# Turning normalised attention output back with two full-width transposes instead of four half-width ones

## The chip, the cores and the metric

The kernel runs on one core of a Trainium2 chip. The metric is device time in microseconds (us) of one execution; the median of three runs is given. Engines are named as in the profile: PE is TensorE (PEld its weight loads), DVE is VectorE, ACT is ScalarE, POOL is GpSimd, SP is SyncE, which issues all DMAs here.

## What is computed

The input is 4 images of 64 channels, 128 x 128 pixels. The reference, cut to what matters here:

```
t   = layernorm(x) as tokens (16384 per image, 64 channels)
h   = t @ w_embed                                   # 128 channels
qkv = layernorm(h) @ w_qkv
x1  = windowed attention of channels 0..63,  windows of 128 rows x 4 columns, + 3x3 depthwise conv of v
x2  = windowed attention of channels 64..127, windows of 4 rows x 128 columns, + 3x3 depthwise conv of v
h   = h + concat(x1, x2) @ w_proj + b_proj
h   = h + gelu(layernorm(h) @ w_fc1) @ w_fc2
x   = x + h @ w_out
out = x + top-2-of-8 experts(layernorm over the last axis of x)
```

In each attention window (512 tokens, 4 heads of 16 channels) the output is softmax(q k) v + conv(v). The change touches how this output is put into the layout of channels on partitions.

## The kernel before, in words

For each of the 4 images the program runs three stages, with all engines meeting at the end of each: embedding, attention, and projection with MLP. A last stage does the experts for all images. Every engine has its own instruction list, written out by hand; semaphores tie the lists together.

The attention stage handles 64 windows per image (32 of each shape), so 256 in all. It is software-pipelined: `pipeline` calls `slot` for every engine once per window step, and a slot works on up to six windows at once. `t.P` is the window whose queries and keys are projected, `t.L` the one whose values are made, `t.M` the one whose score maxima are found, `t.R` the one whose maxima are turned, `t.T` the one whose softmax and value sums run, and `t.F` the one that is finished. On PE a slot has four groups g = 0..3. Each group issues:

- `scores` (L582): two pairs of 128x512 score tiles in transposed form for window T, into the two banks `ST[0]` and `ST[1]`. Each waits until ACT has taken the exponential (L835) of the tile two before it.
- `values` (L592): four matmuls that sum probabilities times values into bank `O`.
- `scores_for_max` (L570): four 64-row matmuls for window M into four banks; they wait until DVE has reduced (`tile_max`, L1007) all tiles of the group before.
- one of the side jobs, all of which share the one PSUM bank `X`: `project_qk` (L602) and `turn_max` (L622) at g = 0, `project_v` (L611) and `turn_v` (L629, two 128x128 transposes) at g = 1, `turn_out` (L638) and `turn_back` (L645) at g = 2.

Window F is finished so. ACT copies `O` to `o_sb` (L848). `turn_out` makes four transposes of 128 tokens each, so that tokens lie on partitions and `X` holds 4 chunks of 128 columns. DVE takes the reciprocal of the sum column (L1014) and multiplies (L1016) into `on_sb`, a tile of 128 tokens x 4 chunks x 64 channels. `turn_back` transposes each chunk back: four transposes of 128 tokens x 64 channels, each of which puts 64 channels x 128 tokens into partitions 0 to 63 of `X`. DVE's `add_conv` (L1025) then adds the convolution result `cv_out` in two instructions of 64 partitions x 256 tokens, and writes into `att`. `cv_out` holds the first 256 tokens of a window on partitions 0 to 63 and the last 256 on partitions 64 to 127. The semaphore of `add_conv` (`s_att`) frees `X` for the next slot's `project_qk`. On DVE the order in a slot is `tile_max` 0, `tile_max` 1, `normalise`, `tile_max` 2, `add_conv`, `tile_max` 3, then two small instructions (L1042, L1044) on the maxima.

POOL does the convolution and splits queries and keys; SP moves them into place with 16 DMAs per slot (L431), and the maxima with 2 (L440).

Of the kernel before, what the change touches and what calls it, by code (L numbers as in the profile page):

```python
# [11 lines left out]
P = 128  # L12
# [3 lines left out]
HB = C // 2  # L16
# [6 lines left out]
KC = WT // P  # L23
# [96 lines left out]
def build(nc, x, w_embed, g1, b1, w_qkv, conv_w0, conv_b0, conv_w1, conv_b1, w_proj, b_proj, g2, b2,  # L120
# [7 lines left out]
    with ExitStack() as ctx:  # L128
        def sb(name, shape, dt=F32):
            return ctx.enter_context(nc.sbuf_tensor(name, shape, dt))  # L130
# [10 lines left out]
        o_sb = sb("o_sb", [P, WT])  # L141
# [8 lines left out]
        ident = sb("ident", [P, P])  # L150
# [12 lines left out]
        on_sb = sb("on_sb", [P, KC, HB])  # L163
# [51 lines left out]
        SM, ST, O, X = [ps[:, 0:2, :], ps[:, 2:4, :]], bank[4:6], bank[6], bank[7]  # L215
# [75 lines left out]
        def settle(eng):  # L291

            eng.sem_inc(s_settled, 1)
# [49 lines left out]
        def att_view(win, a):  # L343

            rows = att[HB * win.branch:HB * win.branch + HB, :]
            if win.branch == 0:
                return rows.rearrange("p (h m c) -> p h m c", m=NW, c=SS)[:, 64 * a:64 * a + 64, win.w, :]
            return rows[:, win.w * WT:win.w * WT + WT].rearrange("p (y c) -> p y c", y=SS)[:, :, 64 * a:64 * a + 64]

        def grid(ap, win):  # L350

            if win.branch == 0:
                return ap.rearrange("p (y c) -> p y c", c=SS)
            return ap.rearrange("p (y c) -> p y c", y=SS)
# [160 lines left out]
        def _(pe):  # L515
# [3 lines left out]
            for b in range(B):  # L519
# [27 lines left out]
                if b == 0:  # L547
                    pe.wait_ge(s_w, DMA * n_weights)
                    pe.wait_ge(a_nm, NP + 3)
                    for f in range(NF):  # L550
                        mm = pe.transpose(bank[0][:, P * f:P * f + P], fc2[:, f, :], ident[:, :])
# [80 lines left out]
                def turn_out(t):  # L632
                    pe.wait_ge(s_oev, t.nF + 2)
                    pe.wait_ge(s_vke, t.nL + (2 if t.L else 1))
                    pe.wait_ge(s_mxe, t.nR + (2 if t.R else 1))
                    pe.wait_ge(s_att, t.nF + 4)
                    for c in range(KC):
                        mm = pe.transpose(X[:, P * c:P * c + P], o_sb[:, P * c:P * c + P], ident[:, :])  # L638
                    mm.then_inc(s_ot, 1)

                def turn_back(t):
                    pe.wait_ge(s_on, t.nF + 2)
                    settle(pe)
                    for c in range(KC):
                        mm = pe.transpose(X[0:HB, P * c:P * c + P], on_sb[:, c, :], ident[:, :])  # L645
                    mm.then_inc(s_bt, 1)

                def slot(t):
                    for g in range(KC):
                        if t.T:  # L650
                            scores(t, NH * g)
                            scores(t, NH * g + 1)
                        if g == 0 and t.P:
                            project_qk(t)
                        if g == 2 and t.F:
                            turn_out(t)
                        if g == 0 and t.F:
                            values(t.F, t.nF, KC - 1)
                        if g > 0 and t.T:
                            values(t.T, t.nT, g - 1)  # L660
                        if g == 1 and t.L:
                            project_v(t)
                        if t.T:
                            scores(t, NH * g + 2)
                            scores(t, NH * g + 3)
                        if t.M:
                            scores_for_max(t, g)
                        if g == 0 and t.R:
                            turn_max(t)
                        if g == 1 and t.L:  # L670
                            turn_v(t)
                        if g == 2 and t.F:
                            turn_back(t)
# [263 lines left out]
        def _(dve):  # L937
# [24 lines left out]
            for b in range(B):  # L962
# [58 lines left out]
                def add_conv(t):  # L1021
                    dve.wait_ge(s_bt, t.nF + 2)
                    dve.wait_ge(s_cv, t.nF + 2)
                    for a in range(2):
                        ins = dve.tensor_tensor(  # L1025
                            att_view(t.F, a),
                            grid(X[0:HB, 256 * a:256 * a + 256], t.F),
                            grid(cv_out[HB * a:HB * a + HB, t.F.v, :], t.F), ALU.add)
                    ins.then_inc(s_att, 1)

                def slot(t):
                    for g in range(KC):
                        if t.M:
                            tile_max(t, g)
                        if g == 1 and t.F:
                            normalise(t)
                        if g == 2 and t.F:
                            add_conv(t)
                    if t.M:
                        m = mx[:, t.M.q % 2]  # L1040
                        dve.wait_ge(s_red, U // 2 * (t.nM + 1) + 1)
                        dve.tensor_scalar(mxh[:, :, :], m[:, :, 0, :], 1 / MAXUNIT, None, ALU.mult).then_inc(s_mh, 1)  # L1042
                        dve.wait_ge(s_mh, t.nM + 1)
                        dve.scalar_tensor_tensor(out=m[:, :, 1, :], in0=mxh[:, :, :], scalar=-MAXUNIT, in1=m[:, :, 0, :],  # L1044
                                                 op0=ALU.mult, op1=ALU.add).then_inc(s_mxs, 1)
# [335 lines left out]
```

## Time and profile before

| | |
|---|---|
| median of 3 runs | 6199.36 us (6198.18 to 6200.91) |
| profiled execution, its own time | 6204.01 us |
| its span, first to last instruction | 6202.2 us |
| mean granted TensorE clock | 0.94 of full speed |
| busy over the span | PE 91%, DVE 71%, ACT 60%, POOL 60% |
| attention stage, first to last `turn_back`, image 0 | 180.5 us to 1060 us |

Busy shares are averages over stages with different limits; the stage that the change touches has to be read by itself. In the timeline a merged row gives the start in us, the length from the first start to the last end in us, the engine, the line, the operation, its tiles and how many instructions are merged; in brackets stands the idle time of that engine before it and who ended it. Matmuls overlap each other in these rows, since each has a fixed latency, so what one costs PE is the distance between starts, not its length.

### The profile page before, as it was taken

The numbers are of one execution on the slowest core, as the hardware profiler recorded it, in microseconds if no ns is written. First come the engines' busy times: TensorE is split into PE (matmuls) and PEld (weight loads), VectorE is DVE, ScalarE is ACT, GpSimd is POOL, SyncE is SP. The second block draws the span as 40 slices with busy tenths as digits, with TensorE's granted clock in tenths as the row PEclk, the third lists the DMA queues.
The fourth block names the chain that finished last, engine by engine and source line by source line (L and its number), as shares of the span: only waits on it lengthen the run. The fifth ranks groups of instructions, "written<-read, shape, count | busy, mean of one in ns | idle before, by whom it ended". The sixth has DMA issues, their size and how long they took to land. (4 is left out here: it accounts for less than half of the span.)

```text
span 6202.2 us, 104638 instructions
## 1 busy us (share of the span) xinstructions
PE 5643.7 (91%) x28078; PEld 1982.7 (32%) x28078; DVE 4382.2 (71%) x9473; ACT 3749.7 (60%) x8085; POOL 3693.0 (60%) x6554
## 2 busy tenths in 40 slices
PE   4999998986999998967999998959999989898988
PEld 3222222432222223442222223432222224344443
DVE  6777886556777885567778874467778865476776
ACT  4777776335777774355777773357777753355554
POOL 5777775126777773147777771157777741266666
PEclk6999999987999999978999999969999999888998
DMA  2111111121111111121111111121111111111111
GB/s 67 40 39 39 39 39 39 46 57 43 39 39 39 39 39 41 46 62 37 39 39 39 39 35 46 39 64 39 39 39 39 39 36 47 42 41 41 45 44 31
DMA packets 330193, 262.25 MB, mean 42 GB/s; under 512 B 89744, under 2 KB 288208, under 8 KB 329680
## 3 DMA queue, kind: packets, MB, share of 16 engines
q1 hardware_dynamic: 329680, 256.35, 18.0%
q8 instruction: 207, 3.39, 0.2%
q14 instruction: 306, 2.51, 0.1%
HBM read 69.39 MB, written 50.33 MB: 19 GB/s over the span
## 5 line engine op out<-in xcount | busy, mean ns | idle before, releaser
L1007 DVE TENSOR_REDUCE mx<-ps 128x2 f32<-128x1024 f32 x2048 | 2414.2, 1221 | 736.9 <-PE ps L570 731.4
L835 ACT ACTIVATE work<-ps 128x512 f32<-128x512 f32 x4096 | 2227.6, 599 | 722.0 <-PE ps L582 688.5
L582 PE MATMUL ps<-work 98*128 98x512 f16 (+1 forms) x4096 | 1346.6, 385 | 32.3 <-ACT work L835 7.9
L1306 POOL TENSOR_TENSOR cv_acc<-cv_acc,cv_tmp 128x192 f32<-128x192 f32 (+1 forms) x1792 | 1126.6, 629 | 0.0
L592 PE MATMUL ps<-work,vaug 128*20 128x512 f32 x8192 | 1080.6, 599 | 36.4 <-ACT work L835 3.8
L1300 POOL TENSOR_SCALAR cv_tmp<-vT,cw 128x192 f32<-128x192 f32 (+1 forms) x2048 | 893.2, 439 | 323.2 <-POOL cv_acc L1306 323.2
L877 ACT ACTIVATE work<-ps,cols 128x512 f32<-128x512 f32 x512 | 351.8, 687 | 757.3 <-PE ps L688 753.7
L570 PE MATMUL ps<-work 64*128 64x512 f16 x4096 | 633.8, 388 | 116.2 <-DMA work<-parts 79.5
L582 PEld LDWEIGHTS ps<-work 98*128 98x128 f16 (+1 forms) x4096 | 335.3, 97 | 1182.8 <-ACT work L835 737.2
L1212 POOL TENSOR_TENSOR lnr<-mv,konst 128x4 f32<-128x4 f32 (+1 forms) x224 | 45.4, 203 | 1061.2 <-DVE mv L959 1061.2
L748 PE MATMUL ps<-work,att 128*128 128x512 f32 x1024 | 541.4, 672 | 7.4 <-DVE imgT L1177 7.4
L891 ACT ACTIVATE imgT<-ps,work 128x128 f32<-128x128 f32 x1024 | 291.9, 368 | 328.8 <-PE ps L748 328.8
L688 PE MATMUL ps<-imgT 128*128 128x512 f32 x1024 | 483.0, 594 | 3.6 <-DVE imgT L1071 3.6
L1294 POOL TENSOR_SCALAR cv_acc<-vT,cw,cb 128x256 f32<-128x256 f32 x256 | 140.5, 549 | 554.3 <-ACT vT L859 554.3
L954 DVE BATCH_NORM_STATS2 stat<-ps 128x6 f32<-128x128 f32 x1024 | 220.4, 284 | 145.3 <-PE ps L721 129.7
L1269 POOL TENSOR_TENSOR parts<-qk_sb,parts 128x512 f16<-128x512 f32 x256 | 296.2, 1157 | 20.5
L602 PE MATMUL ps<-imgT,wqk 128*128 128x512 f32 x512 | 291.3, 652 | 7.5 <-ACTq L298 4.7
L1177 DVE SCALAR_TENSOR_TENSOR work<-ps,work 128x128 f32<-128x128 f32 x512 | 176.0, 344 | 172.2 <-PE ps L748 146.5
L1214 POOL TENSOR_TENSOR lnr<-lnr,konst 128x4 f32<-128x4 f32 (+1 forms) x224 | 286.3, 1278 | 17.6
L570 PEld LDWEIGHTS ps<-work 64*128 64x128 f16 x4096 | 117.7, 94 | 546.9 <-issue 339.9
L592 PEld LDWEIGHTS ps<-work,vaug 128*20 128x20 f32 x8192 | 147.6, 97 | 439.0 <-ACT work L835 230.1
L748 PEld LDWEIGHTS ps<-work,att 128*128 128x128 f32 x1024 | 197.3, 206 | 263.5 <-issue 212.4
(130 smaller groups left out, 6892.2 us busy)
## 6 DMA issues: line engine op xcount, KB each, us to landing
work<-parts SPq DMA_DIRECT2D x4096, 32.0 KB, 2.0
work<-in_x SPq DMA_DIRECT2D x128, 128.0 KB, 2.8
xn_scratch<-work SPq DMA_DIRECT2D x128, 128.0 KB, 2.4
imgT<-xn_scratch SPq DMA_DIRECT2D x128, 128.0 KB, 2.7
imgT<-in_x SPq DMA_DIRECT2D x128, 128.0 KB, 2.7
x_scratch<-imgT SPq DMA_DIRECT2D x128, 128.0 KB, 2.3
att<-x_scratch SPq DMA_DIRECT2D x32, 512.0 KB, 4.3
out<-work SPq DMA_DIRECT2D x32, 512.0 KB, 3.2
```

Source lines behind the costliest of these rows:

```text
L570: mm = pe.matmul(SM[p][:, odd, :], qcat[lo:lo + PAIRS, t.M.q, head(j), P * i:P * i + P], kcat[lo:lo + PAIRS, t.M.q, head(j), :], start=Tru ...
L582: pe.matmul(ST[u % 2], kcat[0:depth_of(j), t.T.q, head(j), P * i:P * i + P], qcat[0:depth_of(j), t.T.q, head(j), :], start=True, stop=True ...
L592: mm = pe.matmul(O[32 * j:32 * j + VW, :], vaug[:, win.v, 2 * (g % 2) + g // 2, j, :], probs[:, (NH * g + j) % 8, :], start=(g == 0), stop ...
L688: pe.matmul(CF[f % 2], fc1[:, P * f:P * f + P], c_mT[:, M.k % 2, :], start=True, stop=True) \
L748: mm = pe.matmul(DY[t % 2][:, h, :], d_xT[:, cur.k, t, :], d_ew[:, 4 * h:4 * h + 4, :].rearrange("p e n -> p (e n)"), start=True, stop=True)
L835: act.activation(probs[:, u % 8, :], ST[u % 2], ACT.Exp).then_inc(s_exp, 1)
L877: act.activation(c_g[:, M.k % 4, f, :], CF[f % 2], ACT.Gelu, bias=BF1[f]).then_inc(c_gl, 1)
L891: a = act.activation(d_scaled[:, e, t % 4, :], DY[t % 2][:, e // 4, P * (e % 4):P * (e % 4) + P], ACT.Copy, scale=d_gate[:, cur.k % 2, t, ...
L1007: dve.tensor_reduce(mx[:, t.M.q % 2, :, 0, 2 * g + p], SM[p], AX.X, ALU.max, negate=True) \
L1269: pool.tensor_tensor(part[:, 1, :], qk_sb[:, :], part[:, 0, :], ALU.subtract).then_inc(s_lo, 1)
L1300: pool.tensor_scalar(tmp[n % 2][cut], src, wgt, 0.0, ALU.mult, ALU.add).then_inc(s_cvc, 1)
L1306: pool.tensor_tensor(acc[cut], acc[cut], tmp[(n - 1) % 2][cut], ALU.add).then_inc(s_cvc, 1)
```

## The change

`turn_out` puts its four chunks into `X` in the order 0, 2, 1, 3, so that after `normalise` (not changed) `on_sb` holds chunk 0 beside chunk 2, and chunk 1 beside chunk 3. `turn_back` transposes two neighbouring chunks at once: 128 tokens x (2 x 64 channels) gives 128 partitions x 128 tokens, the first chunk's channels on partitions 0 to 63 and the second's on 64 to 127. There are two such transposes instead of four. The result fills columns 0 to 255 of `X`, with the first 256 tokens on the lower and the last 256 on the upper partitions, and `add_conv` reads `X` at the same partitions as `cv_out`. Nothing else differs.

```diff
                     for c in range(KC):
-                        mm = pe.transpose(X[:, P * c:P * c + P], o_sb[:, P * c:P * c + P], ident[:, :])
+                        at = 2 * (c % 2) + c // 2
+                        mm = pe.transpose(X[:, P * at:P * at + P], o_sb[:, P * c:P * c + P], ident[:, :])
                     mm.then_inc(s_ot, 1)
 
                 def turn_back(t):
                     pe.wait_ge(s_on, t.nF + 2)
                     settle(pe)
-                    for c in range(KC):
-                        mm = pe.transpose(X[0:HB, P * c:P * c + P], on_sb[:, c, :], ident[:, :])
+                    for c in range(KC // 2):
+                        mm = pe.transpose(X[:, P * c:P * c + P],
+                                          on_sb[:, 2 * c:2 * c + 2, :].rearrange("p a x -> p (a x)"), ident[:, :])
                     mm.then_inc(s_bt, 1)
...
                     for a in range(2):
                         ins = dve.tensor_tensor(
                             att_view(t.F, a),
-                            grid(X[0:HB, 256 * a:256 * a + 256], t.F),
+                            grid(X[HB * a:HB * a + HB, 0:256], t.F),
                             grid(cv_out[HB * a:HB * a + HB, t.F.v, :], t.F), ALU.add)
                     ins.then_inc(s_att, 1)
```

On PE, the third group (g = 2) of an attention slot, from `turn_out` on, reads so before (a row is a line, an operation, output and input tile, the output's partitions x elements, and a count):

```order
L638 MATMUL ps<-ident,o_sb 128x128 x4
L592 MATMUL ps<-work,vaug 20x512 x4
L582 MATMUL ps<-work 128x512 x2
L570 MATMUL ps<-work 128x512 x4
L645 MATMUL ps<-ident,on_sb 64x128 x4
L582 MATMUL ps<-work 128x512 x2
L592 MATMUL ps<-work,vaug 20x512 x4
```

and with the change:

```order
L639 MATMUL ps<-ident,o_sb 128x128 x4
L592 MATMUL ps<-work,vaug 20x512 x4
L582 MATMUL ps<-work 128x512 x2
L570 MATMUL ps<-work 128x512 x4
L646 MATMUL ps<-ident,on_sb 128x128 x2
L582 MATMUL ps<-work 128x512 x2
L592 MATMUL ps<-work,vaug 20x512 x4
```

Four transposes of 64 output partitions become two of 128; no other instruction of PE appears, goes or changes place (from the second edit on, lines stand one or two further down).

On DVE, the same stretch of a slot before:

```order
L1014 RECIPROCAL rec<-ps 128x16
L1016 TENSOR_TENSOR on_sb<-ps,rec 128x256
L1007 TENSOR_REDUCE mx<-ps 128x2 x2
L1025 TENSOR_TENSOR att<-ps,cv_out 64x64x4 x2
L1007 TENSOR_REDUCE mx<-ps 128x2 x2
```

and with the change:

```order
L1016 RECIPROCAL rec<-ps 128x16
L1018 TENSOR_TENSOR on_sb<-ps,rec 128x256
L1009 TENSOR_REDUCE mx<-ps 128x2 x2
L1027 TENSOR_TENSOR att<-ps,cv_out 64x64x4 x2
L1009 TENSOR_REDUCE mx<-ps 128x2 x2
```

DVE's list is the same in order, count and shape; only the partitions that L1025 (now L1027) reads from `ps` are others.

## Rows read from the trace of the kernel before

**Rows 1.** Page, parts 1 and 2: PE busy and granted clock in 40 slices

```profile
PE 5643.7 (91%) x28078; PEld 1982.7 (32%) x28078; DVE 4382.2 (71%) x9473; ACT 3749.7 (60%) x8085; POOL 3693.0 (60%) x6554
...
PEclk6999999987999999978999999969999999888998
```

**Rows 2.** Windows, attention of image 0: length, PE, PEld, DVE, ACT, POOL, clock, DMA

```profile
180.00:620.00 440.00, 432.41 (x2531) 118.50 (x2531) 349.52 (x437) 323.31 (x659) 335.19 (x595) 1.00 0.19 39
```

**Rows 3.** Timeline, one attention slot around `turn_back` (the four transposes removed)

```profile
700.10 0.63 PE L638 MATMUL ps<-ident,o_sb 128*128 128x128 f32 x4
...
701.64 0.61 PE L582 MATMUL ps<-work 98*128 98x512 f16 x2
...
702.07 1.08 ACT L835 ACTIVATE work<-ps 128x512 f32<-128x512 f32 x2 [1.08 <-PE ps L582]
...
702.18 0.61 PE L570 MATMUL ps<-work 64*128 64x512 f16 x4
...
702.61 2.36 DVE L1007 TENSOR_REDUCE mx<-ps 128x2 f32<-128x1024 f32 x2 [0.69 <-PE ps L570]
...
702.72 0.62 PE L645 MATMUL ps<-ident,on_sb 128*64 128x128 f32 x4
...
703.18 0.60 PE L582 MATMUL ps<-work 98*128 98x512 f16 x2
703.66 1.08 ACT L835 ACTIVATE work<-ps 128x512 f32<-128x512 f32 x2 [0.51 <-PE ps L582]
...
705.00 0.85 DVE L1025 TENSOR_TENSOR att<-ps,cv_out 64x256 f32<-64x256 f32 x2
705.12 2.30 ACT L835 ACTIVATE work<-ps 128x512 f32<-128x512 f32 x4 [0.38 <-PE ps L582]
...
705.24 0.60 PE L570 MATMUL ps<-work 64*128 64x512 f16 x4
...
705.86 0.79 PE L582 MATMUL ps<-work 98*128 98x512 f16 x2
705.88 2.36 DVE L1007 TENSOR_REDUCE mx<-ps 128x2 f32<-128x1024 f32 x2
...
709.03 0.60 PE L570 MATMUL ps<-work 64*128 64x512 f16 x4
```

**Rows 4.** Timeline, `turn_v` (two 128-column transposes) in that slot, the next `turn_out`

```profile
713.25 0.44 PE L629 MATMUL ps<-ident,v_own 128*128 128x128 f32 x2
...
713.52 0.85 PE L582 MATMUL ps<-work 98*128 98x512 f16 x2
...
714.30 0.63 PE L638 MATMUL ps<-ident,o_sb 128*128 128x128 f32 x4
```

**Rows 5.** Timeline, a slot of the other window shape: `turn_v`, then `turn_back`

```profile
402.29 0.44 PE L629 MATMUL ps<-ident,vT 128*128 128x128 f32 x2
...
402.57 0.61 PE L582 MATMUL ps<-work 98*128 98x512 f16 x2
...
405.86 0.63 PE L645 MATMUL ps<-ident,on_sb 128*64 128x128 f32 x4
...
406.32 0.60 PE L582 MATMUL ps<-work 98*128 98x512 f16 x2
```

**Rows 6.** Lines L645 and L638: weight loads, ns min/median/max

```profile
L645 PEld LDWEIGHTS ps<-ident,on_sb x1024: 108/111/114, 180.5 to 5080.0; 128*64 128x64 f32 x171
...
L638 PEld LDWEIGHTS ps<-ident,o_sb x1024: 137/140/144, 177.8 to 5078.5; 128*128 128x128 f32 x171
```

**Rows 7.** Timeline, before the softmax starts: PE waiting for DVE alone

```profile
140.39 2.36 DVE L1007 TENSOR_REDUCE mx<-ps 128x2 f32<-128x1024 f32 x2 [0.79 <-PE ps L570]
142.80 0.13 PEld L570 LDWEIGHTS ps<-work 64*128 64x128 f16 x4 [2.93 <-DVE mx L1007]
142.80 1.04 PE L570 MATMUL ps<-work 64*128 64x512 f16 x4 [2.02 <-DVE mx L1007]
```

**Rows 8.** Line L1025, `add_conv` on DVE: ns min/median/max

```profile
L1025 DVE TENSOR_TENSOR att<-ps,cv_out x512: 406/417/419, 182.6 to 5080.8; 64x256 f32<-64x256 f32 x171
```

**Rows 9.** Waits of SP's queue: us in total, times, longest

```profile
SPq L293 <- POOL parts L1269: 538.5, 251, 18.3
```

## The prediction

> **What bounds the kernel now.** I read the page first. PE is busy for 91% of the span and no other engine for more than 71%; the granted clock is in its top tenth over most slices [rows 1]. Such a mean can hide the limit of the stage, so I cut out a stretch of attention with the windows view: in 440 us of it PE is busy for 432.4 us, 98%, at a granted clock of 1.00, against 349.5 us for DVE, 335.2 for POOL and 323.3 for ACT [rows 2]. Busy PE time counts overlapping matmuls, so I then went through one slot in the timeline. From one `turn_out` to the next a slot lasts 714.30 - 700.10 = 14.20 us [rows 3, 4]. Around `turn_back` PE's starts follow each other without a hole: L582 at 701.64, L570 at 702.18, L645 at 702.72, L582 at 703.18. ACT, on the other hand, sits idle for 1.08 us and for 0.51 us until PE has made scores, and DVE for 0.69 us until PE has run L570 [rows 3]. So in this place the other engines wait for PE, and what shortens PE's list there moves everything behind it forward.
>
> There are 1024 L645 transposes in the program, so 1024 / 4 = 256 calls of `turn_back` [rows 6], one in each slot that finishes a window.
>
> **What a `turn_back` costs.** What counts is the distance from its first start to the start of the next instruction: 703.18 - 702.72 = 0.46 us in one window shape, and 406.32 - 405.86 = 0.46 us in the other [rows 3, 5]. The 0.62 us of the merged row is longer, since it holds the last one's latency, under which the next matmul already runs.
>
> **What the new one costs.** The kernel already has the very sequence that the change makes, in the same surroundings: `turn_v` is two transposes with 128 weight columns, after L570 and before L582. From its first start to the next L582 it takes 713.52 - 713.25 = 0.27 us [rows 4] and 402.57 - 402.29 = 0.28 us [rows 5]. So the change saves 0.46 - 0.27 = 0.19 us in one shape and 0.18 us in the other, 0.185 us in the mean:
>
> 256 x 0.185 us = 47.4 us.
>
> The bounds: the four starts lie 0.46 / 4 = 0.115 us apart in the mean, so two fewer could save up to 0.23 us per slot (58.9 us) if the wider load cost nothing. From below, a wider load takes 140 ns where the narrow one takes 111 [rows 6]; if all of that, twice 29 ns, stood on PE's path, the saving would be 0.23 - 0.06 = 0.17 us (43.5 us). I take the `turn_v` distance, because it is the same operation with the same neighbours and includes such effects.
>
> **A rule against this change.** The narrow loads take 111 ns and the wide ones 140, 1.26 times as long for twice the columns [rows 6]. The Trainium skill (TensorE: Matmul & The Clock Gate, LDWEIGHTS) states that a weight load takes its number of columns divided by 1.2, in ns, whatever the rows: an estimate of 53 ns for 64 columns and 107 ns for 128. By that alone two wide loads cost as much as four narrow ones, and wherever transposes are held up by their loads the sum would be 0 instead of 47.4 us. The trace does not show the doubling in its load rows, and the `turn_v` distance speaks against it too; it stays a rival below.
>
> **The two edits without a term.** The new order in `turn_out` changes only which columns each transpose writes: same count, same shapes. `add_conv` keeps two instructions of 64 partitions x 256 elements. Before, they read `ps` from partitions 0 to 63 in both halves, beside `cv_out` from 0 to 63 or 64 to 127, and write `att` in either half by window shape; all 512 of them take 406 to 419 ns [rows 8]. Since differing partitions make no difference there, I cost the new reading at 0. Should it cost something, it is covered: see the rival on the slower side.
>
> **Whether the saving passes on.** PE reaches everything behind `turn_back` 0.185 us earlier. Three things could then hold it, and two are close.
> - DVE: the next L570 waits until `tile_max` 2 is done. DVE ends it at 702.61 + 2.36 = 704.97. Where PE waits for DVE alone, it starts 142.80 - (140.39 + 2.36) = 0.05 us after DVE's end [rows 7], here 705.02. PE gets there at 705.24 now [rows 3], and at 705.05 after the change. It fits by 0.03 us.
> - ACT: the second L582 behind `turn_back` needs the exponential that ends at 702.07 + 1.08 = 703.15. That matmul starts at about 703.18 + 0.60 - 0.385 (one L582's length, 0.60 being two of them merged) = 703.40 now, so at 703.21 after. The pair at 705.86 already takes 0.79 us instead of 0.60, since its second matmul waits for an exponential that ends at 705.12 + 2.30 / 2 = 706.27 [rows 3]; but that chain begins at PE's own scores behind `turn_back`, so it moves with them and gives nothing back.
> - SP and POOL: SP's queue waits 538.5 us in 251 slots for POOL's split, 2.1 us each [rows 9]; a slot 0.19 us shorter uses a tenth of it. `add_conv` ends at 705.85, ahead of everything that waits for `X`.
>
> The rest of the slot is unchanged. Outside attention nothing moves. The last window of each image has no other work beside it, and there DVE waits for the transposes themselves, so the four last calls save about the same.
>
> **The sum.** The profiled execution took 6204.0 us, so it becomes 6204.0 - 47.4 = 6156.6 us. It lay 4.65 us above the median of the runs, 6199.36 us; the median then becomes 6152 us, a saving of 0.76%. About 0.2%, 12 us, is what a measurement of this kernel can tell from no change.
>
> **Rivals.**
> - *A neighbour takes over (chance 0.07).* For it: the margins of DVE and ACT are 0.03 and 0.06 us, and every slot repeats them. Against: both are positive, and durations hardly vary. If the wait for DVE were 0.1 us longer than in the one place where it shows, the saving would shrink to 0.185 - 0.07 = 0.115 us, 29 us in all: 6170 us.
> - *The loads bound it (0.05).* Two wide transposes cost what four narrow ones did, 0.46 us. For it: the rule above, and that loads and transposes alternate here. Against: 0.27 us for `turn_v`. Time 6199 us, no change.
> - *More than the sum (0.04).* If dropping two removed the merged row's share, 2 x 0.62 / 4 = 0.31 us [rows 3], it would be 79 us: 6120 us. Against: part of that is latency under which the next matmul runs.
> - *Slower: `add_conv` becomes slow and DVE the limit (0.04).* The place is DVE between `tile_max` 2 and 3. If reading the upper partitions of `ps` while writing the lower ones of `att` doubled both instructions, 0.85 us more, `tile_max` 3 would end at 705.88 + 2.36 + 0.85 = 709.09 instead of 708.24. The next L570, due at 709.03 now and 708.85 after the change [rows 3], would start at 709.14, 0.11 us later than now: 256 x 0.11 = 28 us, so 6227 us. It decides from 0.55 us of growth on (PE begins to wait), and turns into a loss beyond 0.74 us. Against: the three partition pairings of before all take the same 0.42 us [rows 8].
>
> **How the numbers follow.** The forecast gets 0.80. Its own bounds are 43.5 and 58.9 us saved, 6140 to 6156 us, and phases shift against the clock's changes at the stage borders, for which I add the 5 us by which the profiled execution differs from the median: 6135 to 6161. For the range I keep 6138 at the low end and reach up to 6174, which takes in the rival of a neighbour; outside lie the rivals of the loads, of more than the sum, and the slower one, with the forecast's tails. Faster by over 0.2%: 0.80 + 0.07 + 0.04 = 0.91; within 0.2%: 0.05; slower: 0.04.
>
> **What the profile afterwards would show.** L645's count falls from 1024 to 512 as 128-column transposes, with loads of about 140 ns. The start-to-start distance to the next L582 is 0.27 to 0.28 us. A slot lasts about 14.01 us instead of 14.20. L570 behind it comes 2.87 us after the L570 ahead of it instead of 3.06; 2.84 us or more with waits on DVE named in the rows would show the first rival at its edge. `add_conv` stays at 0.42 us. I would be wrong if the distance stayed near 0.46 us, if the idle time of L570 for DVE or of L582 for ACT grew by some tenths of a us per slot, or if `add_conv` took over 0.7 us.

## The result and the profile after

The changed kernel takes 6148.73 us (median of 4 runs, 6141.56 to 6152.13), against 6200.14 us for the kernel before in its 4 runs; the ratio is 0.992, with a 95% interval of 0.9904 to 0.9935. The forecast was 6152 us. Run again later, unaltered (e8 below), the ratio was 0.9941 (0.9926 to 0.9956). The profiled execution took 6152.13 us, 51.9 us less than that of before.

The place itself, in the timeline of the changed kernel (same columns as before; L646 is `turn_back`, L639 `turn_out`, L1009 the reductions, L837 the exponentials, L1027 `add_conv`):

```profile
708.15 0.63 PE L639 MATMUL ps<-ident,o_sb 128*128 128x128 f32 x4
...
709.70 0.61 PE L582 MATMUL ps<-work 98*128 98x512 f16 x2
710.12 1.09 ACT L837 ACTIVATE work<-ps 128x512 f32<-128x512 f32 x2 [1.08 <-PE ps L582]
...
710.24 0.61 PE L570 MATMUL ps<-work 64*128 64x512 f16 x4
710.67 2.36 DVE L1009 TENSOR_REDUCE mx<-ps 128x2 f32<-128x1024 f32 x2 [0.69 <-PE ps L570]
...
710.77 0.44 PE L646 MATMUL ps<-ident,on_sb 128*128 128x128 f32 x2
...
711.05 0.61 PE L582 MATMUL ps<-work 98*128 98x512 f16 x2
...
711.53 1.08 ACT L837 ACTIVATE work<-ps 128x512 f32<-128x512 f32 x2 [0.32 <-PE ps L582]
...
713.11 0.60 PE L570 MATMUL ps<-work 64*128 64x512 f16 x4
```

`turn_back` takes PE 711.05 - 710.77 = 0.28 us to the next start instead of 0.46 [rows 3, 5]. ACT's idle time behind it shrinks from 0.51 to 0.32 us [rows 3], by just that. From one L570 to the next it is 713.11 - 710.24 = 2.87 us instead of 3.06.

The line view of `turn_back` and `add_conv` (ns min/median/max) shows half the count, the wider load, and a DVE instruction that hardly changed, 422 ns for 417 [rows 6, 8]:

```profile
L646 PEld LDWEIGHTS ps<-ident,on_sb x512: 137/140/143, 181.1 to 5036.9; 128*128 128x128 f32 x171
...
L1027 DVE TENSOR_TENSOR att<-ps,cv_out x512: 403/422/428, 183.3 to 5037.8; 64x256 f32<-64x256 f32 x171
```

Where did the 51.9 us come from? The distances between neighbouring `turn_out` starts, read off the timeline, settle the attention stage (medians): 14.09 us becomes 13.91 in the first window shape, 14.20 becomes 14.02 in the second, 0.18 us in each. But the last four distances of an image stay as they were: 13.43, 12.48, 12.15 and 7.73 us before, 13.42, 12.49, 12.15 and 7.72 after. From an image's first `turn_out` to its last it is 881.0 us before and 870.3 after. This is the line view of `turn_out` for image 0, before and after:

```profile
L638 PE MATMUL ps<-ident,o_sb x256: 272/273/328, 177.8 to 1058.8; 128*128 128x128 f32 x128
```

```profile
L639 PE MATMUL ps<-ident,o_sb x256: 272/273/328, 178.5 to 1048.8; 128*128 128x128 f32 x128
```

Over four images that makes 3523.9 - 3481.2 = 42.7 us. The last `turn_back` of an image lies behind these distances, and it gained too: `add_conv` there ends 2.86 us after the start of the last `turn_out` instead of 3.04, another 0.7 us over four images. A further 8.5 us lies in the experts stage, which the change does not touch: from its first to its last expert matmul 787.2 us before and 778.7 after. The experiments show that this stage varies by itself. Together the three make the 51.9 us.

The end of an image's attention shows why four slots give nothing. There no window's queries and keys are projected any more (no L602), PE's list is a microsecond shorter, and PE waits for others: in the first of the four slots at L570 for DVE, in the second at `turn_max` (L622) for DVE, and in the last two at the L582 behind `turn_back` for ACT. The timeline of the kernel before at these places, then that of the changed kernel:

```profile
1018.36 2.36 DVE L1007 TENSOR_REDUCE mx<-ps 128x2 f32<-128x1024 f32 x2
...
1020.87 0.61 PE L570 MATMUL ps<-work 64*128 64x512 f16 x4 [0.21 <-DVE mx L1007]
...
1035.06 0.28 PE L622 MATMUL ps<-ident,mx 128*32 128x128 f32 x1 [0.97 <-DVE mx L1044]
...
1041.10 0.88 PE L582 MATMUL ps<-work 98*128 98x512 f16 x2
```

```profile
1008.42 2.36 DVE L1009 TENSOR_REDUCE mx<-ps 128x2 f32<-128x1024 f32 x2
...
1010.92 0.61 PE L570 MATMUL ps<-work 64*128 64x512 f16 x4 [0.40 <-DVE mx L1009]
...
1025.10 0.28 PE L622 MATMUL ps<-ident,mx 128*32 128x128 f32 x1 [1.16 <-DVE mx L1046]
...
1031.14 0.88 PE L582 MATMUL ps<-work 98*128 98x512 f16 x2 [0.25 <-ACT work L837]
```

The 0.19 us that PE gained has become 0.19 us more of waiting for DVE in the first two. In the last two the idle time ahead of that L582, under 0.05 us before, has grown to 0.25 us, until ACT is done.

### The profile page after: what moved, and what is told of

The parts are those of the page before. It is cut to its first block and busy times, and to the rows that moved or that the text cites. A ratio compares the mean times of both kernels' runs of the same rounds, so it can differ in the third digit from the quotient of the medians.

```text
span 6150.3 us, 103614 instructions
## 1 busy us (share of the span) xinstructions
PE 5589.5 (91%) x27566; PEld 1930.8 (31%) x27566; DVE 4384.6 (71%) x9473; ACT 3753.2 (61%) x8085; POOL 3695.2 (60%) x6554
## 5 line engine op out<-in xcount | busy, mean ns | idle before, releaser
L1009 DVE TENSOR_REDUCE mx<-ps 128x2 f32<-128x1024 f32 x2048 | 2413.9, 1221 | 691.4 <-PE ps L570 682.3
L837 ACT ACTIVATE work<-ps 128x512 f32<-128x512 f32 x4096 | 2226.5, 598 | 677.9 <-PE ps L582 644.4
L582 PE MATMUL ps<-work 98*128 98x512 f16 (+1 forms) x4096 | 1348.7, 386 | 33.9 <-ACT work L837 9.9
L570 PE MATMUL ps<-work 64*128 64x512 f16 x4096 | 633.1, 388 | 118.2 <-DMA work<-parts 79.5
L582 PEld LDWEIGHTS ps<-work 98*128 98x128 f16 (+1 forms) x4096 | 336.1, 97 | 1228.3 <-ACT work L837 791.9
L602 PE MATMUL ps<-imgT,wqk 128*128 128x512 f32 x512 | 291.6, 653 | 7.5 <-ACTq L298 4.7
L570 PEld LDWEIGHTS ps<-work 64*128 64x128 f16 x4096 | 117.6, 94 | 549.5 <-issue 340.5
```

The costliest lines, as they stand in the source:

```text
L570: mm = pe.matmul(SM[p][:, odd, :], qcat[lo:lo + PAIRS, t.M.q, head(j), P * i:P * i + P], kcat[lo:lo + PAIRS, t.M.q, head(j), :], start=Tru ...
L582: pe.matmul(ST[u % 2], kcat[0:depth_of(j), t.T.q, head(j), P * i:P * i + P], qcat[0:depth_of(j), t.T.q, head(j), :], start=True, stop=True ...
L837: act.activation(probs[:, u % 8, :], ST[u % 2], ACT.Exp).then_inc(s_exp, 1)
L1009: dve.tensor_reduce(mx[:, t.M.q % 2, :, 0, 2 * g + p], SM[p], AX.X, ALU.max, negate=True) \
```

## The experiments

Slots are given as the median distance between `turn_out` starts, in the first and in the second window shape; "attention" is the sum over four images from first to last `turn_out`, "experts" the experts stage from its first to its last expert matmul. The results of e3 and e4 are incomplete, since half of each window's attention output is left out. e2 to e5 were executed once each.

| kernel | slot, us | attention, us | experts, us | profiled execution, us |
|---|---|---|---|---|
| before | 14.09 / 14.20 | 3523.9 | 787.2 | 6204.0 |
| changed | 13.91 / 14.02 | 3481.2 | 778.7 | 6152.1 |
| e1 order only | 14.09 / 14.21 | 3524.6 | 785.2 | 6202.7 |
| e2 four wide | 14.12 / 14.23 | 3531.6 | 773.1 | 6198.1 |
| e3 two narrow | 13.91 / 14.02 | 3481.8 | 781.8 | 6158.0 |
| e4 one wide | 13.91 / 14.02 | 3481.6 | 763.6 | 6138.9 |
| e5 DVE longer | 14.09 / 14.32 | 3541.3 | 766.8 | 6204.4 |
| e6 project_qk between | 13.75 / 13.89 | 3448.2 | 788.9 | 6130.0 |
| e7 turn_max too | 13.75 / 13.89 | 3448.1 | 758.2 | 6099.2 |
| e8 changed again | 13.91 / 14.02 | 3482.5 | 770.2 | 6147.7 |
| e9 turn_v too | 13.93 / 14.21 | 3507.9 | 773.1 | 6174.9 |
| e10 as e6 | 13.75 / 13.89 | 3449.1 | 767.4 | 6109.1 |

**e1, the order alone.** All edits but that of e9 are shown against the changed kernel.

```diff
-                    for c in range(KC // 2):
-                        mm = pe.transpose(X[:, P * c:P * c + P],
-                                          on_sb[:, 2 * c:2 * c + 2, :].rearrange("p a x -> p (a x)"), ident[:, :])
+                    for c in range(KC):
+                        at = 2 * (c % 2) + c // 2
+                        mm = pe.transpose(X[0:HB, P * c:P * c + P], on_sb[:, at, :], ident[:, :])
...
-                            grid(X[HB * a:HB * a + HB, 0:256], t.F),
+                            grid(X[0:HB, 256 * a:256 * a + 256], t.F),
```

> Only the first edit: turn_out writes its chunks in the order 0, 2, 1, 3, turn_back stays at four transposes of 64 columns that undo the order, add_conv reads as before. Theory (the whole gain is the two transposes that are gone from PE's list): an attention slot lasts 14.09 us for the first 28 windows and 14.20 us for the others, as in the kernel before, and the time is within 0.2% of it. Rival (some of the gain came from the order in turn_out): slots shorter by some hundredths of a us. It also shows how much the experts stage, which no edit touches and which was 8.5 us shorter in the changed kernel's profile (from its first to its last L748: 787.2 us before, 778.7 after), varies by itself: if that comes from the change, it is 787 us here; if it varies by itself, it may lie anywhere from 778 to 790.

The ratio to the kernel before is 1.0 (0.9986 to 1.0014), and slots are as before to 0.01 us. The order in `turn_out` costs and gives nothing; the gain comes with the new `turn_back`.

**e2, count against width.**

```diff
-                    for c in range(KC // 2):
+                    for c in (0, 1, 0, 1):
```

> The changed kernel with its two wide transposes issued twice over, so four of 128 columns; it separates count from width. Theory (a transpose costs PE one start-to-start distance of about 0.115 us whatever its width, the wider load adding at most 0.03 us once): four take 0.46 to 0.50 us to the next L582, and a slot lasts 14.09 to 14.13 us in the first shape. Rival (the loads set the pace, 140 ns each or more): 0.56 us or more, slot at least 14.19 us; if a load doubled with its columns, about 0.9 us and 14.5 us.

Slots of 14.12 and 14.23 us, 0.03 above the four narrow ones. The timeline:

```profile
717.89 0.42 PEld L646 LDWEIGHTS ps<-ident,on_sb 128*128 128x128 f32 x4 [0.42 <-issue]
717.89 0.66 PE L646 MATMUL ps<-ident,on_sb 128*128 128x128 f32 x4
...
718.38 0.60 PE L582 MATMUL ps<-work 98*128 98x512 f16 x2
```

Four wide transposes take 718.38 - 717.89 = 0.49 us, four narrow ones 0.46 [rows 3]. Double width costs 0.03 us for the whole group, about the 29 ns by which one wide load is longer than a narrow one [rows 6]. Taken start by start, all of it lies between the first transpose and the second: 0.17 us wide and 0.14 narrow, and every later distance is 0.11 us at either width. So one longer load shows, and the others do not. Even that one does not show everywhere: the four transposes of `turn_out`, as wide but behind L582 instead of L570, have 0.14 us there, and their row is 0.63 us long where this one is 0.66. A price is best read from the same neighbours.

**e3, two narrow ones.**

```diff
-                        mm = pe.transpose(X[:, P * c:P * c + P],
-                                          on_sb[:, 2 * c:2 * c + 2, :].rearrange("p a x -> p (a x)"), ident[:, :])
+                        mm = pe.transpose(X[0:HB, P * c:P * c + P], on_sb[:, 2 * c, :], ident[:, :])
```

> Two transposes of 64 columns instead of two of 128; chunks of on_sb are left out, so half of each window's attention output is missing. Theory: 0.24 us to the next L582 where the two wide ones take 0.28, the wider load costing 0.03 to 0.04 us once; slot 13.87 us in the first shape and 13.98 in the second, if no neighbour takes it up. Rival (the width costs nothing): 0.28 us and slots of 13.91 and 14.02 us as in the changed kernel.

**e4, one wide one.**

```diff
-                    for c in range(KC // 2):
+                    for c in range(1):
```

> One wide transpose instead of two; half of each window's attention output is missing. It takes 0.11 us more off PE's list. Theory (the neighbours are close behind: DVE's second reduction is done 0.08 us, ACT's exponential 0.06 us before PE needs it): PE's list shortens by 0.11 us, but L570 behind it starts only about 0.03 us earlier, no nearer than 2.84 us to the L570 before, with waits on DVE L1009 or ACT L837 in its rows; slots of 13.88 and 13.99 us, so at most 8 us of the 26 are gained. Rival (the margins are wider than the timeline makes them look): slots of 13.80 and 13.91 us, all 26 us gained.

Both leave the slots at 13.91 and 14.02 us, those of the changed kernel. In e3 the two narrow ones take 0.25 us where the wide ones take 0.28, as expected, but nothing of it arrives in the slot. In e4 not even the 0.03 us that I had left it arrives. The timelines show who takes it, e3 first, then e4:

```profile
709.53 0.61 PE L582 MATMUL ps<-work 98*128 98x512 f16 x2
...
710.61 0.41 PE L646 MATMUL ps<-ident,on_sb 128*64 128x128 f32 x2
...
710.86 0.63 PE L582 MATMUL ps<-work 98*128 98x512 f16 x2
711.10 0.10 PEld L582 LDWEIGHTS ps<-work 128*128 128x128 f16 x1 [0.25 <-ACT work L836]
```

```profile
709.36 0.61 PE L582 MATMUL ps<-work 98*128 98x512 f16 x2
709.79 1.08 ACT L837 ACTIVATE work<-ps 128x512 f32<-128x512 f32 x2 [1.08 <-PE ps L582]
709.90 0.60 PE L570 MATMUL ps<-work 64*128 64x512 f16 x4
710.33 2.36 DVE L1009 TENSOR_REDUCE mx<-ps 128x2 f32<-128x1024 f32 x2 [0.69 <-PE ps L570]
...
710.44 0.33 PE L646 MATMUL ps<-ident,on_sb 128*128 128x128 f32 x1
...
710.60 0.71 PE L582 MATMUL ps<-work 98*128 98x512 f16 x2
710.92 0.10 PEld L582 LDWEIGHTS ps<-work 128*128 128x128 f16 x1 [0.33 <-ACT work L837]
...
712.77 0.60 PE L570 MATMUL ps<-work 64*128 64x512 f16 x4
```

The pair of scores behind `turn_back` stretches from 0.61 us to 0.63 and 0.71: its second matmul waits for ACT. Taking one L582's length of 0.385 us off the pair's end gives the start of that second matmul: 711.10 in e3, 710.93 in e4, and 711.28 in the changed kernel. Measured from the start of the pair of scores ahead of it (709.53, 709.36, 709.70), that is 1.57, 1.57 and 1.58 us, though PE had 0.25, 0.16 and 0.28 us of transposes in between. In the kernel before it was 703.40 - 701.64 = 1.76 us [rows 3]. So 1.57 us is the length of a chain that runs from PE to ACT and back: scores, 0.43 us to the exponential, 1.08 us for two exponentials, 0.06 us to PE. The change took PE's list to exactly that length. DVE, the other close neighbour, still had room: its reductions end at 710.33 + 2.36 = 712.69 in e4, and L570 starts 0.08 us later, where 0.05 suffices [rows 7].

**e5, DVE made longer.**

```diff
                     for a in range(2):
+                        dve.tensor_reduce(spare[:, 2 * t.F.v + a:2 * t.F.v + a + 1], X[:, 0:256], AX.X, ALU.max)
+                    for a in range(2):
                         ins = dve.tensor_tensor(
```

(`spare` is a tile of its own, added where the others are made.)

> The changed kernel with two extra reductions of X (128 x 256 each, into an unused column) on DVE just ahead of add_conv, about 0.8 us more there by the 1.22 us of a reduction of 1024 columns; it tests how much DVE has to spare between tile_max 2 and turn_max, which the rival on the slower side needs. Theory as predicted (the next L570 is what DVE would delay; its room is 0.55 us): a slot grows by about 0.8 - 0.55 = 0.25 to 0.35 us, to about 14.2 and 14.3 us. Rival (turn_max comes first: in the slots without a window P, L622 starts 0.89 us after tile_max 3 ends, which leaves 0.24 us of room): a slot grows by about 0.55 to 0.6 us, to about 14.5 and 14.6 us, with DVE L1046 named as what L622 waits for. If DVE had 0.8 us to spare, nothing changes.

The extra reductions take 0.75 us together, and slots grow by 0.18 and 0.30 us. The timeline (L603 is `project_qk`, L623 `turn_max`, L1049 the second small instruction on the maxima):

```profile
705.21 0.75 DVE L1028 TENSOR_REDUCE spare<-ps 128x1 f32<-128x256 f32 x2
...
706.88 0.30 PEld L603 LDWEIGHTS ps<-imgT,wqk 128*128 128x128 f32 x2 [0.38 <-DVE att L1030]
...
710.35 0.28 PE L623 MATMUL ps<-ident,mx 128*32 128x128 f32 x1 [0.27 <-DVE mx L1049]
...
710.47 0.60 PE L583 MATMUL ps<-work 98*128 98x512 f16 x2
```

The size is near what the prediction's way gave, 0.25 to 0.35 us, but the place is not the one it named: PE waits for `add_conv` at `project_qk` and for the maxima at `turn_max`, not at L570. Aligned at `turn_out`, the first instruction behind `project_qk` already comes 0.18 and 0.30 us late, which is all that the slot grows by. The wait at `turn_max`, which the rival priced at 0.55 us or more, costs nothing beyond it, since behind it PE's own wait for ACT vanishes (the L582 pair takes 0.76 us there in the changed kernel, and 0.60 here). Here two waits for different engines in a row do not add up.

**e6 and e7, PE's waits for ACT filled.** In e6 `project_qk` goes between the first two scores; e7 also moves `turn_max` between the first two scores of the second group.

```diff
                             scores(t, NH * g)
-                            scores(t, NH * g + 1)
                         if g == 0 and t.P:
                             project_qk(t)
+                        if t.T:
+                            scores(t, NH * g + 1)
```

> The changed kernel with project_qk moved between the first two scores of a slot, where PE waits about 0.18 us for the exponential of two tiles back. Theory (PE's list and nothing else sets the slot, so a wait filled with PE's own work is a gain): slot shorter by 0.15 to 0.18 us (13.74 and 13.86 us), about 35 to 42 us in all. Rival (DVE or ACT then sets it: the exponential behind the second score comes 0.7 us later, the maxima have 0.24 us to spare): gain under 0.1 us per slot, or a loss, with ACT's idle time before L837 grown.

> As the last, and turn_max moved between the first two scores of the second group, where PE waits 0.15 us. Theory: 0.12 us per slot more than the last (13.62 and 13.74 us), 28 us in all beside it, since turn_max takes 0.12 us from start to start. Rival (neighbours take it up): nothing more than the last, with DVE or ACT named as the releaser.

e6 takes 6122.22 us in its median, a ratio of 0.9874 (0.9852 to 0.9897) to the kernel before; repeated as e10 it gave 0.9869 (0.985 to 0.9888). Slots are 0.16 and 0.13 us shorter than in the changed kernel. In the timeline `project_qk` now starts 0.06 us behind the end of `add_conv` (706.64 + 0.86 = 707.50), so it has found its next neighbour:

```profile
706.64 0.86 DVE L1028 TENSOR_TENSOR att<-ps,cv_out 64x256 f32<-64x256 f32 x2
...
707.32 0.38 PE L582 MATMUL ps<-work 98*128 98x512 f16 x1
...
707.55 0.30 PEld L602 LDWEIGHTS ps<-imgT,wqk 128*128 128x128 f32 x2 [0.17 <-DVE att L1028]
707.56 1.12 PE L602 MATMUL ps<-imgT,wqk 128*128 128x512 f32 x2
...
708.52 0.38 PE L582 MATMUL ps<-work 128*128 128x512 f16 x1
```

e7 gives nothing beyond it: its ratio is 0.9873 (0.9855 to 0.989) and its slots are the same. The two traces show what holds it. The same place in e6, then in e7 (L622 is `turn_max`):

```profile
709.81 0.61 PE L582 MATMUL ps<-work 98*128 98x512 f16 x2
...
710.89 0.28 PE L622 MATMUL ps<-ident,mx 128*32 128x128 f32 x1
...
711.01 0.76 PE L582 MATMUL ps<-work 98*128 98x512 f16 x2
```

```profile
709.29 0.61 PE L582 MATMUL ps<-work 98*128 98x512 f16 x2
...
710.37 0.39 PE L582 MATMUL ps<-work 98*128 98x512 f16 x1
...
710.60 0.27 PE L622 MATMUL ps<-ident,mx 128*32 128x128 f32 x1
...
710.85 0.10 PEld L582 LDWEIGHTS ps<-work 128*128 128x128 f16 x1 [0.32 <-ACT work L838]
710.86 0.39 PE L582 MATMUL ps<-work 128*128 128x512 f16 x1
```

The second score starts 710.86 - 709.29 = 1.57 us after the pair ahead of it in e7, and 711.01 + 0.76 - 0.385 - 709.81 = 1.58 us after it in e6, the same within the rounding of the rows. It is the chain of e3 and e4 again. `turn_max` stood ahead of the waiting score, where a shorter list only makes PE wait longer; `project_qk` stood behind it and so came out of the time that follows the wait. That is why e6 gained and e7 did not.

**e8, the changed kernel again.**

> The changed kernel once more, unaltered. Theory: slots of 13.91 and 14.02 us to the hundredth, the attention stages 42 to 43 us shorter in sum than before; the rest of the 52 us between the two profiled executions lay in the experts stage and varies from execution to execution, so the median is 43 to 50 us under that of the kernel before. Rival (the experts stage is shorter because of the change): its length from the first to the last L750 is 778 to 780 us again and the difference stays at 51 to 52 us.

The median is 6153.41 us, 40.8 us under that of the kernel before in the same series (6194.16), a little less than the 43 to 50 us expected. Attention took 3482.5 us, 41.4 less than before; the experts stage 770.2 us, 8.5 less than in the first profile of the same program. Over all kernels that stage, whose code is the same in all of them, lies between 758.2 and 788.9 us, and in e6 and e10, which are one and the same program, it took 788.9 and 767.4 us. The windows view of it in these two (columns as in [rows 2]) shows the granted clock with it, 0.88 and 0.91:

```profile
5329.80:6118.70 788.90, 711.49 (x1901) 328.50 (x1901) 567.63 (x2137) 421.68 (x1381) 505.67 (x748) 0.88 0.14 40
```

```profile
5330.40:6097.80 767.40, 690.36 (x1902) 319.35 (x1901) 567.17 (x2137) 422.05 (x1381) 505.36 (x748) 0.91 0.15 41
```

PE is busy for 21 us less with the same work, and the stage is 21.5 us shorter. So a difference of 8.5 us there is no evidence of an effect of the change. What sets the clock in it stays open.

**e9 and e10, one more wait filled.** The edit of e9 is shown against e6; e10 is e6 unaltered.

```diff
+                        if g == 2 and t.L:
+                            turn_v(t)
                         if t.T:
                             scores(t, NH * g + 1)
...
-                        if g == 1 and t.L:
-                            turn_v(t)
```

> As e6_qk_between, and turn_v moved between the first two scores of the third group, where PE waits 0.24 us for the exponential of two tiles back. Theory (a wait of PE for ACT that is filled with PE's own work is a gain, as far as ACT's chain allows: second score at the earliest 1.57 us after the score pair ahead of it began, a distance that was the same in the kernels with two wide, two narrow and one wide transpose): 0.1 to 0.14 us per slot more than e6_qk_between (13.62 and 13.77 us), about 30 us in all. Rival (the exponential that follows comes 0.2 us later because ACT first copies what turn_v wrote, and the wait only moves): no gain or a small loss against e6_qk_between, with ACT's idle time before the copy L865 or PE's before L582 grown.

> The kernel of e6_qk_between unaltered, as the base for the run beside it. Slots of 13.75 and 13.89 us, attention stages 3448 us in sum, a median some 70 to 80 us under the kernel before; the experts stage anywhere from 758 to 790 us.

The theory failed here: 0.9967 (0.9956 to 0.9979), slots of 13.93 and 14.21 us, worse than e6 by 0.18 and 0.32 us. The timeline shows the rival at work:

```profile
709.12 0.38 PE L629 MATMUL ps<-ident,v_own 128*128 128x128 f32 x2
709.38 0.39 PE L582 MATMUL ps<-work 128*128 128x512 f16 x1
709.54 0.37 ACT L866 COPY vaug<-ps 128x256 f32<-128x256 f32 x1 [0.21 <-PE ps L629]
709.81 1.09 ACT L838 ACTIVATE work<-ps 128x512 f32<-128x512 f32 x2
710.01 0.63 PE L639 MATMUL ps<-ident,o_sb 128*128 128x128 f32 x4 [0.24 <-ACT vaug L866]
```

ACT must copy what `turn_v` wrote before its next exponential, and `turn_out` must wait for the same copy, since both use `X`. A later `turn_v` delays both engines. Nor was there anything to gain: `turn_v`, like `turn_max`, stood ahead of the waiting score, and that score starts as long after the pair ahead of it in e9 as in e6, 1.57 us in the first shape and 1.81 in the second.

## Why the prediction was right, and where it was off

- *PE bounds the slot around `turn_back`.* Right: what came off PE's list there came off 59 of 63 slot distances per image, 0.18 us each, all but 0.01 us of it.
- *The new `turn_back` costs what `turn_v` costs.* Right: 0.28 us, as predicted from an instruction pair that the kernel already had. By the load rule of the Trainium skill (TensorE: Matmul & The Clock Gate, LDWEIGHTS), a load takes time in proportion to its columns. Had loads set the pace, that would have cancelled the gain; the trace disagrees with the rule here, 140 ns for twice the columns of 111. e2 shows besides that four wide transposes cost only 0.03 us more than four narrow ones.
- *The other edits cost nothing.* Right: e1 for the order, 422 against 417 ns for `add_conv`.
- *The count.* Off. The term took all 256 calls; 4 x 59 = 236 slot distances gave 0.18 us, 42.5 us, and the very last call of each image another 0.18, so 43 us instead of 47.4. In the last four slot distances of each image, without `project_qk`, PE waits for DVE and then for ACT, and the gain became waiting there. The prediction said rightly that the last call saves as much; the four slots ahead of it it did not read.
- *The margins of the neighbours.* DVE's 0.03 us held. ACT's 0.06 us was not there: I had counted 0.05 us from DVE's end to PE's start but nothing from ACT's, and that handover takes 0.06 us. The change uses up ACT's room to the hundredth. It lost hardly anything by it, which was luck and not foreseen, and e3 and e4 show that anything more would have been lost.
- *The rival on the slower side.* e5 gives 0.18 and 0.30 us for 0.75 us of extra DVE time. Growing by that much would have been a loss in the second shape, but by the wait at `project_qk`, where the prediction put it at L570. The room there is also smaller than the 0.55 us it named, about 0.4 us in the second shape by an estimate from the trace of the changed kernel: `add_conv` ends 5.76 us after the start of `turn_out`, `project_qk` starts at 6.21, and 0.06 us of that is handover. `add_conv` did not grow, so it did not come up.
- *The total.* The median lay 3.3 us under the forecast of 6152 us, closer than the terms deserve: 42.7 us from attention where 47.4 were predicted, and 8.5 us in the profiled execution from an experts stage that varies by itself. That the two misses partly cancelled was luck.

## What to carry to other kernels

Look for the sequence that a change will make elsewhere in the same trace, with the same neighbours before and behind: its start-to-start distance prices the change better than any row's length. For every engine close behind, write the whole chain that comes back to the engine that was relieved, with its handovers, and compare lengths; it tells what of a gain arrives and where the next gain must be made, and it has to be done for fill and drain as well as for the steady slot. An engine that waits on a neighbour in a fixed place can be given its own work there, if that work stood behind the wait (moved from ahead of it, it only makes the wait longer) and if nothing that this neighbour or the next job needs hangs on it.

## What the runs showed that I had not expected

The experts stage takes from 758.2 to 788.9 us with the same code, and the granted clock in it goes along (0.88 and 0.91 in e6 and e10, the same program). The spread is 0.5% of the kernel's time, where this change is worth 0.6 to 0.8% by the two ratios. The median distances within a stage at a granted clock of 1.00, by contrast, repeat to 0.01 us between executions of the same program, so for changes of this size the slot distance is the sharper measure.

Three kernels with two wide, two narrow and one wide transpose have the same slots, though PE is busy for 432.4 of 440 us of the same attention stretch both before the change and after, 98%. A busy share near full did not mean that everything taken from that engine would be time saved.
